# Another order of the same work in the attention stage of a sentence tower

**Profile.** One profiled execution on the slowest core, in us unless ns is written; L12 is line 12 of the kernel. 1 busy time (PEld: TensorE's weight loads), 2 busy tenths in 40 slices (PEclk: granted clock), 3 DMA queues, 4 the chain that ended last, 5 costly groups with the idle time before them and its releaser, 6 DMA issues. The chain is left out here.

```text
span 3282.9 us, 98847 instructions
## 1 busy us (share of the span) xinstructions
PE 3102.7 (95%) x35236; PEld 2455.0 (75%) x35237; DVE 1982.7 (60%) x6084; ACT 1528.8 (47%) x4954; POOL 1054.7 (32%) x1515
## 2 busy tenths in 40 slices
PE   2999999999999999976999999979999999979999
PEld 2888888888888888865988989856666666646667
DVE  2666666666666666644444444438878888853332
ACT  1444444444444444432333333328777888742222
POOL 1223333333333333323000000037777888820000
PEclk9999999999999999987999999969999999979999
DMA  7000000000000000012111111100111000000000
GB/s 135 9 9 18 18 19 19 17 18 18 19 18 18 17 19 19 16 72 77 41 42 41 41 42 41 42 25 23 45 47 33 20 19 21 19 5 18 19 22 19
DMA packets 85956, 96.55 MB, mean 29 GB/s; under 512 B 22114, under 2 KB 77156, under 8 KB 85336
## 3 DMA queue, kind: packets, MB, share of 16 engines
q1 hardware_dynamic: 67240, 55.42, 6.2%
q0 software_dynamic: 18352, 36.22, 4.0%
HBM read 57.47 MB, written 33.82 MB: 28 GB/s over the span
## 5 line engine op out<-in xcount | busy, mean ns | idle before, releaser
L1235 ACT ACTIVATE hT<-bank,wb 128x128 f32<-128x128 f32 x816 | 225.8, 375 | 432.1 <-ACTq L1231 432.1
L1345 PE MATMUL bank<-shared,hT 128*128 x1632 | 301.5, 335 | 0.0
L1618 DVE TENSOR_REDUCE nm<-bank 128x3 f32<-128x384 f32 x512 | 260.1, 549 | 62.8 <-PE bank L1772 62.6
L106 POOL TENSOR_TENSOR ln_ve<-ln_mv,consts 128x1 f32<-128x1 f32 x192 | 36.5, 190 | 774.9 <-POOLq L105 774.9
L1437 POOL DMA_INDIRECT shared<-yslots,yrows x64 | 69.3, 1082 | 660.0 <-POOLq L1142 640.5
L1345 PEld LDWEIGHTS bank<-shared,hT 128*128 128x128 f32 x1632 | 261.5, 190 | 16.6 <-issue 0.2
L501 ACT ACTIVATE shared<-bank,nmax 128x128 f32<-128x128 f32 x768 | 269.4, 398 | 3.2 <-ACTq L498 2.5
L1492 ACT ACTIVATE ex<-bank 128x384 f32<-128x384 f32 x512 | 222.0, 485 | 85.0 <-PE bank L1784 83.5
L1784 PE MATMUL bank<-shared,kp 32*128 32x384 f32 x1024 | 238.0, 540 | 3.7 <-ACT ex L1492 3.3
L1328 PE MATMUL bank<-zT,wb 128*128 128x128 f32 x1632 | 212.1, 280 | 2.9
L1328 PEld LDWEIGHTS bank<-zT,wb 128*128 128x128 f32 x1632 | 195.1, 194 | 17.1 <-issue 17.1
(11 more groups left out here) (338 smaller groups left out, 7444.6 us busy)
## 6 DMA issues: line engine op xcount, KB each, us to landing
zt<-zslots SPq DMA_DIRECT2D x136, 96.0 KB, 1.9
yslots<-yt SPq DMA_DIRECT2D x136, 96.0 KB, 1.6
out<-ob SPq DMA_DIRECT2D x16, 366.0 KB
shared<-in_moe_w SPq DMA_DIRECT2D x1, 4608.0 KB, 15.0
moe_w<-in_a SPq DMA_DIRECT2D x5, 582.0 KB
shared<-in_a SPq DMA_DIRECT2D x5, 576.0 KB
moe_w<-in_moe_w SPq DMA_DIRECT2D x2, 1152.0 KB
zslots<-zrow,slot_ids POOLq DMA_INDIRECT x128, 2.4
```

What stands on the lines that cost most here:

```text
L1235: last = act.activation(hT[p][:, P * m:P * m + P], ps[2 * p + i][:, P * k:P * k + P], ACT.Gelu_apprx_tanh, bias=wb[p][:, F + HF + m:F + HF ...
L1345: last = pe.matmul(ps[4 + p][:, 0:D], hT[p][:, P * m:P * m + P], w2[:, bass.ds(e * (MT * D) + m * D, D)], start=(m == 0), stop=(m == MT - 1))
L1618: v.tensor_reduce(out=nm[x % 2][:, at:at + 3], in_=ps[i][:, 0:N3].rearrange("p (n j) -> p n j", j=P), op=ALU.max, axis=AX, negate=True).th ...
```

**Starting point.**

| what | value |
|---|---|
| time, median of 3 runs | 3286.33 us (3279.75 to 3288.53) |
| the profiled execution's own time, and its span | 3285.27 us, 3282.9 us |
| the attention stage, by its first and last sums into `h` | 2172 to 2937 us |
| busy over the span: PE, DVE, ACT, POOL | 95%, 60%, 47%, 32% |
| busy from 2700 to 2800 us: PE, DVE, ACT, POOL | 98.71, 85.64, 79.14, 84.27 us |

**Computes.**

```python
h = h + ffn_out + bk_scale * (feats_c @ out_w + out_b)      # experts, spectral term
x = layernorm(h)
q, k = (x @ Wq + bq) * scaling, x @ Wk + bk                 # 24 sub-heads of 8
v = x @ Wv + bv                                             # 12 heads of 16
attn = softmax(nan_to_num(q @ k.T))                         # per sub-head
attn = attn[:, :, 0] - lambda_full * attn[:, :, 1]          # pairs of sub-heads
ctx = attn @ v
ctx = ctx * rsqrt(mean(ctx * ctx) + 1e-5) * subln_w * (1.0 - LAMBDA_INIT)
h = h + ctx @ Wo + bo
```

**Patch.** Each engine's loop runs over `B + 7` steps in place of `B + 8`, and the calls in it stand in another order with other offsets; GpSimd's order is kept. Banks 6 and 7 change roles (maxima, context, output, keys and the normed input in bank 7; features, queries and values in bank 6), and the waits for bank readers are set anew. No operation is added or dropped. The new loops of three engines, as the diff adds them, and the new waits:

```diff
 # GpSimd
-                for b in range(B + 8):
+                for b in range(B + 7):
                     if valid(b):
                         gather(b)
                     if valid(b - 7):
                         rms(b - 7)
                     if valid(b):
                         mix(b)
                     if valid(b - 1):
                         norm(b - 1)
...
 # ScalarE (each call is under "if valid(its argument)")
+                for b in range(B + 7):
+                        exps(b - 4, 1)
+                        k_evac(b - 2)
+                        v_evac(b - 3)
+                        k_alone(b - 2)
+                        context_evac(b - 5)
+                        q_evac(b - 2)
+                        cxT_evac(b - 7)
+                        exps(b - 4, 2)
+                        fT_evac(b)
+                        queries_below_max(b - 3)
+                        exps(b - 4, 3)
+                        make_y(b - 1)
+                        exps(b - 3, 0)
+                        yT_evac(b - 1)
...
 # VectorE
                 def differences(x):
+                    if x:
+                        v.wait_ge(S["cx_in"], x)
                     v.wait_ge(S["x_in"], x + 1)
...
+                for b in range(B + 7):
+                        scale_context(b - 7)
+                        mean_variance(b - 1)
+                        differences(b - 6)
+                        maxima(b - 3, 3)
+                        squares(b - 6)
+                        bound_maxima(b - 3)
+                        bound_exps(b - 4, 1)
+                        inverse_sums(b - 5)
+                        queries_with_max(b - 3)
+                        maxima(b - 2, 0)
+                        signs(b - 5)
+                        square_sums(b - 6)
+                        add_spectral(b)
+                        add_out(b - 7)
+                        maxima(b - 2, 1)
+                        mean_squares(b - 6)
+                        bound_exps(b - 4, 2)
+                        weighted(b - 5)
+                        bound_exps(b - 4, 3)
+                        maxima(b - 2, 2)
+                        statistics(b)
+                        bound_exps(b - 3, 0)
...
 # TensorE
                 def q_proj(x):
                     pe.wait_ge(S["yT_in"], x + 1)
-                    if x + 2 < B:
-                        pe.wait_ge(S["fT_in"], x + 3)
+                    if x:
+                        pe.wait_ge(S["v_in"], x)
...
                 def v_proj(x):
                     pe.wait_ge(S["yT_in"], x + 1)
-                    pe.wait_ge(S["q_in"], x + 1)
+                    if x + 2 < B:
+                        pe.wait_ge(S["h_in"], x + 3)
...
                 def maxima_T(x):
                     pe.wait_ge(S["nm_in"], x + 1)
-                    if x + 3 < B:
-                        pe.wait_ge(S["h_in"], x + 4)
-                    elif x >= 4:
+                    if x >= 4:
                         pe.wait_ge(S["cxT_in"], x - 3)
...
                 def y_T(x):
                     pe.wait_ge(S["y_in"], x + 1)
-                    if x:
-                        pe.wait_ge(S["v_in"], x)
...
+                    if x >= 6:
+                        pe.wait_ge(S["o_free"], x - 5)
...
                 def features_T(x):
                     if x >= 2:
-                        pe.wait_ge(S["yT_in"], x - 1)
+                        pe.wait_ge(S["q_in"], x - 1)
...
+                for b in range(B + 7):
+                        scores_T(b - 4, 2)
+                        scores(b - 3, 3)
+                        q_proj(b - 2)
+                        context_T(b - 7)
+                        contexts_back(b - 5)
+                        features_T(b)
+                        maxima_T(b - 3)
+                        scores(b - 2, 0)
+                        scores_T(b - 4, 3)
+                        features(b)
+                        out_proj(b - 7)
+                        scores(b - 2, 1)
+                        scores_T(b - 3, 0)
+                        v_proj(b - 2)
+                        y_T(b - 1)
+                        scores(b - 2, 2)
+                        scores_T(b - 3, 1)
+                        k_proj(b - 1)
+                        contexts(b - 4)
```

More of the change, by code:

```diff
@@ L1496, in cxT_evac @@
                     act.wait_ge(S["cxT_ps"], x + 1)
-                    act.activation(cxT[0:DH, :], ps[6][0:DH, 0:2 * P], ACT.Copy).then_inc(S["cxT_in"], 1)
+                    act.activation(cxT[0:DH, :], ps[7][0:DH, 0:2 * P], ACT.Copy).then_inc(S["cxT_in"], 1)
                 def make_y(x):
@@ L1510, in fT_evac @@
                     act.wait_ge(S["fT_ps"], x + 1)
-                    act.activation(fT[:], ps[7][0:11, 0:P], ACT.Copy).then_inc(S["fT_in"], 1)
+                    act.activation(fT[:], ps[6][0:11, 0:P], ACT.Copy).then_inc(S["fT_in"], 1)
                 def context_evac(x):
@@ L1526, in q_evac @@
                     act.wait_ge(S["q_ps"], x + 1)
-                    act.activation(qp[x % 2][:], ps[7][:, 0:2 * P], ACT.Copy).then_inc(S["q_in"], 1)
+                    act.activation(qp[x % 2][:], ps[6][:, 0:2 * P], ACT.Copy).then_inc(S["q_in"], 1)
                 def queries_below_max(x):
@@ L1534, in k_evac @@
                     act.wait_ge(S["k_ps"], x + 1)
-                    act.activation(kp[x % 3][:], ps[6][:, 0:2 * P], ACT.Copy).then_inc(S["kp_in"], 1)
+                    act.activation(kp[x % 3][:], ps[7][:, 0:2 * P], ACT.Copy).then_inc(S["kp_in"], 1)
                 def k_alone(x):
@@ L1543, in v_evac @@
                     act.activation(vv[x % 4][:].rearrange("p (n w) -> p n w", w=32)[:, :, 0:HV],
[L1544 to L1552, removed]
+                                   ps[6][:, 0:D].rearrange("p (n w) -> p n w", w=HV), ACT.Copy).then_inc(S["v_in"], 1)
+                for b in range(B + 7):
+                    if valid(b - 4):
+                        exps(b - 4, 1)
                     if valid(b - 2):
-                        make_y(b - 2)
+                        k_evac(b - 2)
                     if valid(b - 3):
                         v_evac(b - 3)
-                    if valid(b - 4):
-                        queries_below_max(b - 4)
                     if valid(b - 2):
[L1560 to L1568, removed]
+                        k_alone(b - 2)
+                    if valid(b - 5):
+                        context_evac(b - 5)
                     if valid(b - 2):
@@ L1572, in _ @@
                         cxT_evac(b - 7)
-                    if valid(b - 2):
-                        k_alone(b - 2)
+                    if valid(b - 4):
+                        exps(b - 4, 2)
+                    if valid(b):
+                        fT_evac(b)
+                    if valid(b - 3):
+                        queries_below_max(b - 3)
+                    if valid(b - 4):
+                        exps(b - 4, 3)
+                    if valid(b - 1):
+                        make_y(b - 1)
+                    if valid(b - 3):
+                        exps(b - 3, 0)
+                    if valid(b - 1):
+                        yT_evac(b - 1)
             @block.vector
@@ L1631, in queries_with_max @@
                         v.wait_ge(S["qe_in"], x)
-                    v.tensor_tensor(qn[:], ps[6][:, 0:2 * P], qp[x % 2][:], ALU.add).then_inc(S["qn_in"], 1)
+                    v.tensor_tensor(qn[:], ps[7][:, 0:2 * P], qp[x % 2][:], ALU.add).then_inc(S["qn_in"], 1)
                 def bound_exps(x, k):
@@ L1702, in add_out @@
                     v.wait_ge(S["o_ps"], x + 1)
[L1703 to L1739, removed]
@@ L1740, in _ @@
+                    v.tensor_tensor(hb, hb, ps[7][:, 0:D], ALU.add).then_inc(S["o_free"], 1)
+                for b in range(B + 7):
                     if valid(b - 7):
                         scale_context(b - 7)
[L1742 to L1745, removed]
                     if valid(b - 1):
                         mean_variance(b - 1)
+                    if valid(b - 6):
+                        differences(b - 6)
+                    if valid(b - 3):
+                        maxima(b - 3, 3)
+                    if valid(b - 6):
+                        squares(b - 6)
+                    if valid(b - 3):
+                        bound_maxima(b - 3)
@@ L1748, in _ @@
                     if valid(b - 4):
                         bound_exps(b - 4, 1)
+                    if valid(b - 5):
+                        inverse_sums(b - 5)
+                    if valid(b - 3):
+                        queries_with_max(b - 3)
+                    if valid(b - 2):
+                        maxima(b - 2, 0)
+                    if valid(b - 5):
+                        signs(b - 5)
+                    if valid(b - 6):
+                        square_sums(b - 6)
+                    if valid(b):
+                        add_spectral(b)
@@ new lines, in _ @@
+                    if valid(b - 7):
+                        add_out(b - 7)
```

(102 more changed lines are left out.)

**Predicted.** GpSimd was taken to bound the kernel at 10.83 us a steady sentence, a period the new order would keep. Less a one-time saving, 3286 - 5 = 3281 us, with 3260 to 3303 us in 8 cases of 10.

**Effect.** Run time went up by 0.61%.

The new order takes 3302.19 us (median of 5 runs, 3300.04 to 3307.92); beside it the old one takes 3280.99 us. The ratio is 1.0061, with a 95% interval of 1.0046 to 1.0076: slower by 0.6%, some 20 us. The profiled execution took 3300.04 us with a span of 3297.3 us, 14.4 us more than the profiled one of before.

A forecast was written before the change was run, and what follows sets the result against it.

The forecast's parts named there:

- GpSimd bounds the old order: GpSimd's gathers, mixing and norm between powers: no wait but its own short hand-overs, setting 10.83 us a steady sentence.
- The other engines fit under it in the new order: TensorE, ScalarE and VectorE in the new loops: by count they just fit, so the period stays near 10.83 us.
- some 10.4 us: What TensorE, ScalarE and VectorE need a sentence by the old order; GpSimd adds 0.4 us.
- a late step of the old order: TensorE's contexts once no sentence is left to mix: the step falls from 10.83 to 10.42 us.
- VectorE's and GpSimd's distances: After the power: VectorE's spectral sum at 5.4 us, mix needs about 4.1; mean squares about 7.6, GpSimd wants them 8.5.
- ScalarE's late exps as the way to the other side: They push TensorE past GpSimd: 0.4 us on 60 sentences, less 5, gives 3305 us; slower by over 0.3%, chance 0.26.
- A saving of 3 to 6 us once: Latency inside a loop step, with a little at the fill: 3 to 6 us saved once, not a whole period.
- 5.7: Scaling the context to adding the output, inside a step: from 7.54 us to some 5.7 us by the new order.
- 7.6: VectorE has the next mean squares at about 7.6 us after the power, before GpSimd wants them at 8.5.

**Why the prediction was wrong.**

It said: GpSimd sets the old order's 10.83 us a sentence, its work is not changed, the other engines fit under that, so the period stays and 3 to 6 us are saved once, 3281 us. The measured 3302.19 us lies in the range of 3260 to 3303, but the time moved the other way.

- **GpSimd bounds the old order: right.** With its mix cut to 32 of 192 features the old order took 30 us less (3255.22 us) and its period fell from 10.83 to 10.64 us. Cutting ScalarE's masked queries instead left the 10.83 us in place for most of the stage.
- **The other engines fit under it in the new order: wrong, and this is the step that failed.** I took some 10.4 us as what the others need, from a late step of the old order, and carried it over; for the new order I added up VectorE's and GpSimd's distances and never TensorE's. The 10.4 us was too low even for the old order: in that late step TensorE no longer had the products of the features. With GpSimd's mix cut the old order took 10.64 us a sentence, and in its first sentences, uncut, it took the same (2247.32 to 2257.95 us in the rows below). The new order takes 11.25 us, with GpSimd's mix cut as without.
- **The main cause is TensorE's longer path in the new order.** With GpSimd's mix cut in both orders, the new one takes 0.61 us a sentence more (11.25 against 10.64 us), 43 us in all (3297.92 against 3255.22 us). With ScalarE's masked copies also cut from three to one, 0.56 us of it stays (10.91 against 10.35 us) and makes 34 us (3271.64 against 3237.89 us). By the rows of that last pair TensorE spends 0.32 us more on contexts and small products, 0.25 us of it where the output projection stands alone between scores, and 0.24 us more on scores, nearly all of it where the next sentence's transposed scores start only 0.12 us after ScalarE's third exps end. From 2600 to 2860 us the profile puts no wait of TensorE in the new order down to VectorE; its waits there are for ScalarE's normed input, 0.5 us each, or show as "issue". That the placing of the calls does this is read from the timelines; it was not tried one call at a time, and VectorE was not made lighter.
- **Why only 20 us and not more:** the old order gave away 0.19 us a sentence to GpSimd (10.83 against 10.64 us), so the uncut orders differ by 0.42 us in most undisturbed sentences and by 0.63 us in the first five. With weight loads under way, GpSimd's gathers held both orders to 11.6 to 11.7 us. The new order with GpSimd's mix cut stayed at 11.25 us all through, so GpSimd has no part in that figure.
- **ScalarE's late exps as the way to the other side: right in kind, but not as what tells the orders apart.** It was priced at 0.4 us for 60 sentences and 3305 us, and given too small a chance. In the new order, one masked copy in place of three took 0.34 us off the period and 12 us off the time, so TensorE does wait there. But the same cut took 0.29 us off the old order once GpSimd's mix was cut too, so the copies explain only 0.05 us of the difference. That 3305 us came close is partly chance: the longer TensorE path and the 20 or so sentences held by GpSimd were in neither sum.
- **A saving of 3 to 6 us once: missed.** The first sum into `h` comes 5.5 us earlier (2166.7 against 2172.2 us), but the first root-mean-square power starts 0.4 us later, and from the last spectral sum to the last output sum it is 63.5 us where it was 63.9 us. Inside a step, scaling the context to adding the output took 6.51 us (2700.68 to 2707.19), not 5.7, and scaling started 0.5 us after the power ended. The next mean squares came 8.6 us after the power, not 7.6.

The old order, uncut, by the timeline of PEld, one of its first sentences:

```profile
2247.32 1.02 PEld L1795 LDWEIGHTS bank<-ex,vv 128*32 128x32 f32 x24 [0.23 <-issue]
2257.95 1.02 PEld L1795 LDWEIGHTS bank<-ex,vv 128*32 128x32 f32 x24 [0.23 <-issue]
```

The overlap that the late exps spoil is described by the Trainium skill, "TensorE: Matmul & The Clock Gate", section "The mechanism" of its part on packing small matmuls: a weight load runs beside matmuls in flight only where the row groups differ. The trace agrees: two score pairs in different 32-row groups take 0.86 us when issued together, and 1.49 us when the second waits for ScalarE. The granted clock was 1.00 from 2600 to 2860 us in both kernels, so the clock has no part. The Trainium skill, "Perfetto Trace Analysis", section "Identifying the Most-Contended Engine", warns that matmul busy time is a poor measure of how near TensorE is to its limit; the trace agrees, with 260.00 of 260 us busy in a kernel from which a cut on ScalarE took 0.34 us a sentence.

**What to carry to other kernels.**

When an order of work is changed and one engine sets the pace, add up the new order for each of the other engines, TensorE's changes between kinds of matmul too; what they needed in the old order does not carry over, and a step that is taken as their measure must still hold all of their work. A cut that shortens the new order should be tried in the old one as well: here it gave nearly the same in both, so it did not explain the difference. An engine that is busy all the time in a profile can still be waiting, and the test is to shorten what it may be waiting for and look at the period. One step fewer in a software-pipelined loop saves nothing by itself when the functions keep their distances and only the indices move.

**What was not expected of the hardware.**

GpSimd's operations change length with what VectorE does beside them. These rows are from the timelines of the old order and then of the new one:

```profile
2510.73 0.52 DVE L1639 TENSOR_SCALAR ex<-ex 128x768 f32<-128x768 f32 x1
2510.80 1.28 POOL L1447 TENSOR_SCALAR shared<-shared,mixw 128x192 f32<-128x192 f32 x1 [0.21 <-POOLq L1454]
```

```profile
2702.29 0.76 POOL L1447 TENSOR_SCALAR yrow<-yrow,mixw 128x192 f32<-128x192 f32 x1 [0.21 <-POOLq L1454]
2702.48 1.02 DVE L1618 TENSOR_REDUCE nm<-bank 128x3 f32<-128x384 f32 x2 [0.91 <-PE bank L1774]
```

The same multiplication takes 1.28 us beside a bounding of exps in on-chip memory and 0.76 us beside a maximum read from a bank, while the power went from 2.31 to 2.54 us. With the mix cut to 32 features it took 0.91 us beside a bounding and 0.36 us with VectorE idle:

```profile
2711.47 0.54 DVE L1643 TENSOR_SCALAR ex<-ex 128x768 f32<-128x768 f32 x1
2711.53 0.91 POOL L1447 TENSOR_SCALAR shared<-shared,mixw 128x32 f32<-128x32 f32 x1
2713.07 0.36 POOL L1447 TENSOR_SCALAR shared<-shared,mixw 128x32 f32<-128x32 f32 x1 [0.21 <-POOLq L1454]
```

At either size the multiplication grew by about as long as the bounding took: 0.52 us more beside 0.52 us, and 0.55 us more beside 0.54 us.

Where GpSimd ran without a wait, the new order's sentence was 10.54 us (2332.91 to 2343.45) against 10.83 us: the new order does suit GpSimd better, which was of no use once another engine had become the slowest. The Trainium skill, "GPSIMD Engine Reference", section "Specifications", says that GpSimd shares its way into on-chip memory with VectorE and contends with some of its modes; the trace agrees, by these pairs of rows.
